# V stored by heads in DRAM, and the last weight casts issued from the FFN's fifth pair of tiles on

### What is the reference?

```python
q = (x @ Wq).reshape(B, T, H, Dh); k = ...; v = ...      # H = 16, Dh = 128, T = 4096, D = 2048
scores = jnp.einsum('bthd,bshd->bhts', q, k) * mask      # tril of ones
attn = jax.nn.softmax(scores / T ** 0.5, axis=-1)
out = jnp.einsum('bhts,bshd->bthd', attn, v).reshape(B, T, H * Dh) @ Wo
x = x + layernorm(attention(layernorm(x)))
g = einsum('th,ih->ti', xf, gate_w) * gate_s             # 5632 x 2048
u = einsum('th,ih->ti', xf, up_w) * up_s
out = einsum('ti,hi->th', silu(g) * u, down_w) * down_s
x = x + layernorm(ffn(layernorm(x)))
```

### Which lines change?

`vscr` was four quarters of heads, a partition's 512 columns of a token tile in one piece; it is now 16 heads, and all token tiles of a head's partition are in one piece. The store of a job therefore writes four pieces of 128 columns for each partition where it wrote one of 512, and the load of a head reads one piece for each partition where it read 32 (18 on even cores). The last casts, one for each pair of tiles, are issued in pairs n = 4 and up, where they were issued in pairs n = 1 and up.

```diff
@@ act_program
+    def v_row(u, q):
+        return vscr[4 * q:4 * q + 4, :, u, :].rearrange("h p e -> p h e")
+
+    def v_stage(k):
+        return c.vst[k][:].rearrange("p (h e) -> p h e", h=4)
@@ vstore
-        E.dma_start(vscr[q, :, u, :], c.vst[n % 4][:]).then_inc(S[f"vst{n % 4}"], 16)
+        E.dma_start(v_row(u, q), v_stage(n % 4)).then_inc(S[f"vst{n % 4}"], 16)
@@ pool_program
-        if 0 < n <= K.late:
-            cast(73 - K.late + n)
+        if 4 <= n < 4 + K.late:
+            cast(70 - K.late + n)
@@ v_load
         E.dma_start(c.vh[h % 2][:, 0:K.nk * 128].rearrange("p (u e) -> p u e", e=128),
-                    vscr[h // 4, :, 0:K.nk, (h % 4) * 128:(h % 4 + 1) * 128]).then_inc(S[f"vin{h % 2}"], 16)
+                    vscr[h, :, 0:K.nk, :]).then_inc(S[f"vin{h % 2}"], 16)
@@ build_nc
-        ("vscr", [4, 128, NX, 512], BF16, "Internal"),
+        ("vscr", [H, 128, NX, 128], BF16, "Internal"),
```

### What did one profiled run look like?

How to read it: one execution, slowest core, us unless ns; L and a number is a source line. 1 busy time by engine, 2 the same in 40 slices (tenths; PEclk the granted TensorE clock), 3 DMA queues, 4 the chain that set the end, 5 groups by cost and what they waited for, 6 DMA issues and landing times.

```text
span 3495.2 us, 53451 instructions; the slowest of 8 cores (3384.7 to 3495.2 us)
## 1 busy us (share of the span) xinstructions
PE 3389.7 (97%) x17692; PEld 1682.7 (48%) x17692; DVE 2043.0 (58%) x2701; ACT 1322.5 (38%) x1734; POOL 354.3 (10%) x673
## 2 busy tenths in 40 slices
PE   6999999999999999999989999999999999999997
PEld 3444444544544555555544455666444444444443
DVE  3332005787877888887785666666445444433446
ACT  3333115776666777777772321111000222111001
POOL 1100001111111111111111221111000000000002
PEclk9999999999999999999999999999999999999998
DMA  8433517776776665577955578666787776544557
GB/s 209 140 124 108 116 37 90 133 127 133 134 133 126 128 143 139 140 136 103 110 171 175 185 228 249 236 238 239 216 268 216 229 218 211 152 154 148 152 153 272
DMA packets 237698, 578.23 MB, mean 165 GB/s; under 512 B 109744, under 2 KB 126128, under 8 KB 211120
## 3 DMA queue, kind: packets, MB, share of 16 engines
q1 hardware_dynamic: 194016, 402.74, 37.3%
q0 software_dynamic: 21840, 148.91, 24.3%
q10 hardware_dynamic: 21568, 23.08, 2.1%
HBM read 544.26 MB, written 210.76 MB: 216 GB/s over the span
## 4 chain that ended last, share of the span: by engine, by line
PE 87%; DMA 6%; DVE 4%; issue 2%; ACT 1%; POOL 0%; SPq 0%; DVEq 0%; ACTq 0%; POOLq 0%
PE ps L791 24%; PE ps L623 16%; PE ps L573 12%; PE ps L844 12%; PE ps L661 7%; PE ps L641 7%; PE ps L736 6%; DMA vh<-vscr 2%; DVE acc L948 1%; DMA gr<-guc 1%; DMA xs<-x 1%; PE ps L538 1%; DMA sdw<-vh 1%; DMA fscr<-fb 0%; PE ps L711 0%
## 5 line engine op out<-in xcount | busy, mean ns | idle before, releaser
L1429 ACT ACTIVATE P<-ps 128x1024 bf16<-128x1024 f32 (+2 forms) x752 | 738.3, 984 | 371.9 <-PE ps L641 299.1
L948 DVE TENSOR_TENSOR acc<-acc,P 128x1024 f32<-128x1024 f32 (+4 forms) x752 | 743.9, 989 | 84.3 <-ACT P L1429 14.2
L623 PE MATMUL ps<-xT_o,wr_o 128*128 128x512 bf16 (+1 forms) x3072 | 752.2, 371 | 2.3 <-ACT kh L1420 0.4
L791 PE MATMUL ps<-z,gw 128*128 128x512 bf16 x2464 | 533.8, 380 | 3.9 <-DMA gw<-sgu 3.9
L573 PE MATMUL ps<-wv,xT_o 128*128 128x512 bf16 x2048 | 451.9, 382 | 7.6 <-DMA wv<-wv 7.6
L623 PEld LDWEIGHTS ps<-xT_o,wr_o 128*128 128x128 bf16 x3072 | 298.4, 98 | 313.5 <-issue 14.8
L661 PE MATMUL ps<-P,vh 128*128 128x512 bf16 (+1 forms) x1760 | 434.0, 340 | 6.8 <-POOL P L1678 6.3
L641 PE MATMUL ps<-qh_o,kh 128*128 128x512 bf16 (+1 forms) x1760 | 434.3, 341 | 4.7 <-ACT P L1429 4.1
L791 PEld LDWEIGHTS ps<-z,gw 128*128 128x128 bf16 x2464 | 241.5, 98 | 296.1 <-issue 6.6
L573 PEld LDWEIGHTS ps<-wv,xT_o 128*128 128x128 bf16 x2048 | 200.1, 98 | 245.4 <-issue 13.6
L844 PE MATMUL ps<-dw,F 128*128 128x512 bf16 x1232 | 267.2, 379 | 0.0
(11 more groups left out here) (132 smaller groups left out, 2540.5 us busy)
## 6 DMA issues: line engine op xcount, KB each, us to landing
guc<-gu POOLq DMA_DIRECT2D x44, 1024.0 KB, 13.8
gr<-guc SPq DMA_DIRECT2D x44, 1024.0 KB, 8.6
gw<-sgu SPq DMA_DIRECT2D x88, 512.0 KB, 4.5
dw<-sdw SPq DMA_DIRECT2D x80, 512.0 KB, 5.0
sgu<-gs POOLq DMA_DIRECT2D x66, 512.0 KB, 5.9
gw<-guc SPq DMA_DIRECT2D x66, 512.0 KB, 4.9
xs<-x SPq DMA_DIRECT2D x30, 1024.0 KB, 5.3
dw<-dwc SPq DMA_DIRECT2D x60, 512.0 KB, 4.9
```

Source lines behind the costliest of these rows:

```text
L623: t = E.matmul(c.ps[:, b:b + w], c.wr[odd][n % 3][:, i * 128:(i + 1) * 128], xT[:, i, src:src + w], start=i == 0, stop=i == 15)
L791: t = E.matmul(c.ps[:, bk:bk + w].rearrange("p (t c) -> p t c", c=128), wt[:, gu * 1024 + k * 128:gu * 1024 + (k + 1) * 128], zf[:, k], st ...
L948: E.tensor_tensor(c.acc[:, dst:dst + w], c.acc[:, dst:dst + w], P[:, src:src + w], op=ALU.add).then_inc(S["zs"], 1)
L1429: E.activation(c.P[g % 6][:, 0:nc], c.ps[:, b:b + nc], AF.Exp, scale=1.0 / 64.0).then_inc(S["edone"], 1)
```

### How long did it take before?

| | |
|---|---|
| time, median of 3 runs | 3489.22 us (3482.98 to 3489.89) |
| the profiled execution | 3497.05 us |
| its span, slowest core (core 5) | 3495.2 us |
| odd cores, even cores | 3489.1 to 3495.2 us, 3384.7 to 3389.6 us |
| TensorE matmul busy on core 5 | 3389.7 us (97%) |
| VectorE, ScalarE, GpSimd busy | 58%, 38%, 10% |
| DMA packets; under 512 bytes | 237698; 109744 |
| V stored (ScalarE's queue) | 128 stores of 128 KB |
| TensorE in 0 to 40 us, 40 to 60 us | busy 15.07 us, 15.65 us |
| TensorE in 2050 to 2100 us, 2100 to 2150 us | busy 46.24 us, 41.61 us |
| granted clock in these two | 1.00, 0.93 |
| 16 matmuls of 384 columns, FFN, when nothing holds them | 2.76 us |

### What happened to the run time?

The kernel needs nearly the same time, 0.26% less.

The changed kernel takes 3478.4 us (median of 10 runs) where the kernel before takes 3487.86 us beside it: ratio 0.9974, 95% interval 0.9964 to 0.9985. The change makes the kernel 9 us faster; 3471 us was forecast, between 3459 and 3487.

What follows compares the result with a forecast made beforehand. TensorE, busy 97% of the span on the odd cores that set the end, was taken as the bound, so only its stops could give time back: 3489 - 13 + 3 - 10 + 2, so 3471 us, between 3459 and 3487.

Steps and rivals of the forecast that it cites:

- The casts, 10 us away and 2 given back for a smaller wait later: FFN's second and third pairs: casts slow row loads, TensorE stands 8.39 us; moving them takes 10 us away, 2 given back.
- the smaller wait: From the FFN's fifth pair on, where a cast of 15 us should fit a pair of 19 us: 2 us given back.
- the feared move of the whole stall to the fifth pair: FFN: casts only move their stall there, small stores cost some 20 us at the start; about 3498 us, slower 0.06.
- The store of V, 3 us more: First 100 us, rings full and x late: four times as many pieces of 256 bytes may cost 3 us.
- The load of V, the whole 13 us away: Load of a head's V: TensorE's three waits on core 5, 13.1 us in all, vanish with 8 KB pieces.
- each of the three should land over 6 us earlier: The three V loads TensorE waits for, at most 5.9 us each: 8 KB pieces take 7.0 us against a 12.7 us median.

### Why was the prediction right on the direction and high on the size?

The main cause of the measured gain is the move of the casts. With it alone the kernel took 3485.4 us against 3494.25 us (ratio 0.9976), and in an earlier run on another chip 3490.5 against 3498.4 us (0.9975); the whole change gave 0.9974 twice. With the new layout of V alone the ratio was 0.9995 and, on the other chip, 0.9978, neither apart from 1 by its interval. The whole change was not timed on these two chips. The forecast was a gain of 18 us, 9 was measured, and 3478.4 us lies in the forecast range of 3459 to 3487 us; the three terms one by one:

- **The casts, 10 us away and 2 given back for a smaller wait later: right in place and mechanism, and 8 us net against 8 to 10 measured.** Casts in the FFN's second and third pairs slowed the row loads, VectorE waited for one and TensorE for VectorE. From the fifth pair on the same loads take 9.4 us beside casts of 13 us, and TensorE waits for nothing. The first FFN block went from 417 to 407 or 408 us on the odd cores, and the kernel with the casts alone is 8 to 9 us faster. Neither the smaller wait nor the feared move of the whole stall to the fifth pair came.
- **The store of V, 3 us more: right in size, wrong in place.** Stage 1 ends 3 to 5 us later; with V stored in 1 KB pieces (and out of order) it ended only 1 us later. But the prediction put the cost into the first 100 us, so that the size fits is luck. It lies at 370 to 400 us, where a store issued behind V's last weights, three weight loads and a cast lands in 29 us instead of 19, and the ring of four buffers, the banks and then TensorE stop.
- **The load of V, the whole 13 us away: this step failed.** It has two errors. The first is of size: 13.1 us was core 5's, the largest of four odd cores (8.7 to 9.9 us on the three others, 10.3 on average), in an execution of 3497 us where the median is 3488. A second trace of the kernel before, of 3493 us, had 7.4 us on average. The second is of mechanism: "each of the three should land over 6 us earlier" took the slow loads of 22 to 26 us, read as loads behind a store of down weights, to be slow through their 256-byte pieces. They are slow because they run beside two casts that GpSimd issues together, 7.5 us after the issue of the store for which the load waits. Pieces of 8 KB save a load that leaves ahead of the casts, if by as little as 0.3 us: 4.7 to 8.7 us. Of its 128 pieces 93 or more are through when the casts' first piece starts, where a load in 4096 pieces of 256 bytes has 611 to 3953 through. Pieces of 8 KB save nothing for a load that leaves behind the casts. In five traces with 8 KB loads, all 14 loads issued behind the pair took 21.9 to 26.7 us, and of the others in the heads from 680 to 1510 us none took over 14.1. With V by heads alone seven of eight odd cores traced kept at least one such load, a wait of 5.6 to 7.8 us, and a stretch at the lower clock behind it: 8 to 10 us of stage 2. Measured beside the old layout on the same chip, the new one shortens stage 2 by 6.7 us (1265.8 to 1259.1) and by 4.4 us (1260.5 to 1256.1), not by 13. The 256-byte loads are caught more often, some while up to 1.5 us ahead (25.5 us), which is why before had two or three of them on six of the eight cores traced.

So V by heads turned mostly two or three slow loads of a core into mostly one or none, and the kernel ends with the slowest of four odd cores. With V by heads alone the store takes 4 to 5 us of that back. In the traced execution of the whole change all four cores got every V load out in time (stage 2 1249.4 us). Its profile looks 20 us faster than the first one of before, while the medians are 9 us apart: the profiled execution of before was 9 us over its median (3497.05 and 3487.86 us), that of the change 3 us under its own. A second trace of the change had a slow load on two of four cores.

How much the V part is worth seems to differ from chip to chip. The whole change was timed where before takes 3487 to 3488 us, and there it gives no more than the casts alone gave elsewhere. On the chip where before takes 3498 us, both parts with V stored in 1 KB pieces, out of order, took 3483.1 us, where the casts alone took 3490.5 us.

Moving the pair of casts 14 us later ended all waits for V and still didn't make the kernel faster than the whole change (0.9987 and 0.9974): a load of down weights was then behind the pair and took 21 us.

The Trainium skill, page "DMA: Bandwidth & Descriptors", section "Why small descriptors are slow (HBM only)", names a fixed cost for each packet, 27% at 256 bytes. The trace agrees in kind: from 1247 to 1510 us in the first traces of before and of the whole change, where every load of V leaves 1.9 to 3.6 us ahead of the pair of casts, the loads take 6.8 to 8.6 us in 256-byte pieces and 4.8 to 6.6 us in 8 KB pieces. But that is 2 us for a load, and the 16 to 20 us that a slow load takes more are another matter.

Two points stay open. One is whether it is chance or the chip that decides how soon the store of down weights lands (4 to 10 us after its issue), and so which side of the pair a load falls on: with 8 KB loads, 11 of 12 odd cores traced on two chips had a slow load, and 2 of 8 in the two traces of the whole change. The other is why, in 13 of 14 cases, an 8 KB load issued just behind the casts gets no piece through for 5 to 11 us, even where it was issued 1 us ahead of the casts' first piece. What makes an execution of before take 3488 rather than 3497 us was traced halfway only, at 3493 us.

### What carries over to other kernels?

A slow transfer has a neighbour: before a layout is changed to make it fast, look at what was issued just ahead of it, how large the pieces of that are, and on which side of it the transfer falls. A wait that depends on two engines' timing varies from run to run; take its size as a mean over all cores that can end last and over more than one trace, not from the slowest core of one. Large transfers that only have to be done some time belong where the loads beside them are a full stage ahead, and moving them is judged by every load that they will meet.

### What did the hardware show that was not expected?

The order of issue decides far more than a fair share would: of two 8 KB loads of 1 MB, the one 0.5 us ahead of two casts landed in 6.4 us, the one 0.6 us behind them in 25.3 us. The records of the single DMA pieces show how. Core 1 of V by heads alone, from the issue of the slow load at 771.72 us to 790 us; q0 is GpSimd's queue, q1 SyncE's, with pieces, MB and share of the 16 engines' time:

```profile
q0 software_dynamic: 71, 1.80, 84.4%
q1 hardware_dynamic: 48, 0.39, 8.9%
```

In these 18 us the load gets 48 of its 128 pieces through. The casts' pieces are of 32 KB, and each holds its DMA engine for about 4.5 us. The same stretch of the kernel before, core 1, 765.2 to 783 us, where the load's pieces are of 256 bytes:

```profile
q1 hardware_dynamic: 48, 0.01, 0.4%
```

Here too 48 pieces of the slow load get through, now of 4096. In both forms the engines take turns by the piece, whatever its size. In the whole change, core 1, from the load's issue at 766.88 us to 771.2 us:

```profile
q1 hardware_dynamic: 113, 0.93, 79.7%
```

That load has nearly all its pieces through before the first of the casts starts. So it is in the five traces with 8 KB loads, for the heads from 720 to 1130 us: of the 14 loads behind the pair, 13 have no piece through before the casts' first one and 48 to 64 until their last one starts; the 86 ahead of the pair have 93 to 128 of 128 through. In three traces with 256-byte loads (two of before, one of the casts alone), 16 of the 49 loads ahead of the pair were caught all the same and took 21.5 to 27.2 us. This is what the larger pieces are good for: fewer turns are needed once the casts have begun, and more of the load is through before.

The Trainium skill, page "DMA: Bandwidth & Descriptors", section "Queues, rings and completion order", says that each DMA engine takes turns between its queues, packet by packet. The trace agrees in kind, with the 48 pieces of the load among the casts' in the stretches above. Turns are no equal shares of time, though, where a piece of one queue holds an engine for about 4.5 us and one of the other, at 8 KB, for about 0.5 us.

Four times as many packets for a store cost little as long as the queues are free: 2.2 us against 1.9. And a wait of TensorE of about 6 us went with 8 to 10 us more of stage 2; on the core shown above the granted clock of the next 10 us was 0.73.
